# A two-layer graph network on one core: phases that end without GpSimd's drain, and two copies moved in the softmax phase's tail

## The chip, the cores and the metric

The kernel runs on one core of a Trainium2 chip. The core's engines are TensorE (PE in the profile; PEld is its weight load), VectorE (DVE), ScalarE (ACT), GpSimd (POOL) and SyncE (SP). The metric is the device time of one execution in microseconds (us). A trailing q (POOLq, ACTq) marks what an engine's instruction queue does itself: issuing transfers, branches, drains, semaphores.

## The reference

6,250 nodes carry 64 features, and 206,250 edges are sorted by the node they lead to. Two layers run one after the other, each on a layer norm and relu of the nodes, and each is added to the nodes:

```
m   = h[src] * (softplus(edge_attr_128 @ W1 + b1) @ W2 + b2) + edge_attr_64 @ W3 + b3
x   = x + segment_sum(m, dst)                              # layer 0
att = relu(concat(h[src], h[dst]) @ W_lin.T + b_lin)       # h is the layer norm and relu of the new x
ex  = exp(att - segment_max(att, dst)[dst])
den = segment_sum(ex, dst)
x   = x + segment_sum(ex / den[dst] * concat(h[src], h[dst]), dst) @ W_out.T + b_out   # layer 1
```

## The kernel before, in words

The edges are padded and dealt out so that partition p holds 1,612 edges in a row. Four phases follow one another, each a function with one `nc.Block()` that holds one program per engine; the four engine programs meet at the end of the block, and the next phase starts behind that meeting.

- `setup_phase` normalises the nodes and stores a table of them (h1_tab).
- `sum_phase` walks over 64 chunks of up to 26 edges per partition. GpSimd gathers one table row per partition with each indirect transfer (L405), the other engines work out the messages and scan them into running sums, and every chunk is stored (s1). At its end GpSimd gathers the sums of the first 12 node tiles (agg_early, L410).
- `node_phase` gathers the other 37 node tiles (agg, L704), normalises the nodes, builds a second table (tab2), scatters one row per node into v with 49 transfers (L710), and gathers one row per partition (open_row, L713) and the first 8 edges of layer 1 (L716).
- `softmax_phase` walks over 55 chunks of up to 31 edges per partition (the last one has 11): GpSimd gathers from tab2 (L956), TensorE forms the logits in `zb_ps` (L1246), and VectorE scans maxima, denominators and numerators into `units` (the parts `mx`, `den`, `num`). Denominators and numerators of a chunk lie side by side in `rows`, 64 columns each, and are stored to s2; the maxima are turned in `max_rows` and stored to `maxima`. Behind the chunks, GpSimd gathers one row per partition of the maxima (seg_m, L959) and of s2 (own_row, L962), and then the 49 node tiles of s2 (L966); VectorE divides them (L1206 to L1208), TensorE multiplies by W_out, and SyncE stores the result.

How a block ends: every engine but GpSimd executes a drain that also reports to a gather semaphore and then waits for a release; GpSimd executes a drain of its own, then waits until the four others have reported, and releases them. The profile puts this on the line of the phase's `with`: L174, L342, L678 and L875 for the four phases.

In the last chunk ScalarE has these steps behind its last exponential (L1007): `max_to_rows(CHUNKS2 - 1)` waits until the store of the chunk before has emptied `max_rows`, copies the maxima (L1018) and issues their store (L1020); `sums_to_rows` copies the denominators and then the numerators into `rows` (both L1013); `num_to_rows` issues their store (L1027). VectorE copies the last column of each part (tail, L1156) behind its last scan (L1139), and then fills `ends` (L106). ScalarE also turns the input of B, which `load_b` brings from v into `vin` (L982, L990).

Of the kernel before, what the change touches and what calls it, by code (L numbers as in the profile page):

```python
# [26 lines left out]
C = 64  # L27
# [30 lines left out]
SIZES2 = [K2] * 48 + [27, 23, 20, 17, 14, 12, 11]  # L58
CHUNKS2 = len(SIZES2)
STARTS2 = [sum(SIZES2[:k]) for k in range(CHUNKS2 + 1)]  # L60
# [4 lines left out]
BLOCKS = 4  # L65
# [106 lines left out]
def setup_phase(nc, d, s, m):  # L172

    with ExitStack() as ctx:  # L174
# [1 line left out]
        h1 = sb("h1", [P, NB, C])  # L176
        xc, sq = sb("xc1", [P, NB, C]), sb("sq1", [P, NB, C])
        stat = sb("stat1", [P, 2 * NB])
        block = ctx.enter_context(nc.Block())

        @block.sync
        def _(sp):
# [156 lines left out]
def sum_phase(nc, d, s, m):  # L339


    with ExitStack() as ctx:  # L342
# [6 lines left out]
        rows = sb("rows1", [P, K, C])  # L349
# [22 lines left out]
        def by_channel(tile, k, channels=C):  # L372
            wide = SIZES[k] + 1
            return tile[:, 0:channels * wide].rearrange("p (c t) -> p c t", t=wide)
# [1 line left out]
        msg_of = lambda k: by_channel(msg, k)  # L376
        run_of = lambda k: by_channel(run, k)
        mask_of = lambda k: by_channel(mask[k % 2], k, C // 4)
        block = ctx.enter_context(nc.Block())
        s1_rows = d.s1.rearrange("(p t) c -> p t c", t=T)  # L380
        v_rows = d.v.rearrange("(p t) c -> p (t c)", t=T)

# [291 lines left out]
def node_phase(nc, d, s, m, fetched):  # L674
# [3 lines left out]
    with ExitStack() as ctx:  # L678
# [14 lines left out]
        ends = sb("ends_in", [P, NB, P])  # L693
        ho = sb("ho", [P, NB, C])
        wo2 = sb("wo2", [C, C])
        block = ctx.enter_context(nc.Block())

        ring = [car[0], car[1], ab[0], ab[1]]

# [172 lines left out]
def softmax_phase(nc, d, s, m, fetched):  # L872


    with ExitStack() as ctx:  # L875
# [4 lines left out]
        vin = sb("vin", [P, K2, C])  # L880
        rows = sb("rows2", [P, K2, 2 * C])
        max_rows = sb("max_rows", [P, K2, C])
        UNIT = C * (K2 + 1)
        units = sb("units", [P, 8 * UNIT])
        b_run, mx, den, num = ([units[:, (2 * i + q) * UNIT:(2 * i + q + 1) * UNIT] for q in range(2)] for i in range(4))
# [12 lines left out]
        def by_channel(tile, k, channels):  # L898
            wide = SIZES2[k] + 1
            return tile[:, 0:channels * wide].rearrange("p (c t) -> p c t", t=wide)  # L900

        full = lambda pair, k: by_channel(pair[k % 2], k, C)
# [19 lines left out]
        res = rows[:, :, :].rearrange("p t c -> p (t c)")[:, 0:NB * C].rearrange("p (b c) -> p b c", c=C)  # L922
        nft = [wt[q][0:C + 1, :] for q in range(2)]
        turn, prod = pw, mask_ps
        block = ctx.enter_context(nc.Block())
        s2_rows = d.s2.rearrange("(p t) c -> p t c", t=T)
        v_rows = d.v.rearrange("(p t) c -> p t c", t=T)
        maxima_rows = d.maxima.rearrange("(p t) c -> p t c", t=T)

        @block.sync  # L930
        def _(sp):
            sp.dma_start(wb[0:C, :], d.wlin_t[C:2 * C, 0:C]).then_inc(s.wb_in, 16)
            sp.dma_start(wb[C:C + 1, :], d.b_lin[0:C].unsqueeze(0)).then_inc(s.wb_in, 16)
            sp.dma_start(wo[0:C, :], d.wout_t[0:C, :]).then_inc(s.wo_in, 16)
            sp.dma_start(wo[C:C + 1, :], d.b_out.unsqueeze(0)).then_inc(s.wo_in, 16)
            for i, k in enumerate(FETCHED2):
                if k >= G2:
                    sp.wait_ge(s.q_ready, BLOCKS * (k - G2 + 1))
                fetch_rows(nc, sp, m.row_at2, i, d.tab2, g[k % G2][:, K2 - 1, :], s.fetched2_in[k % G2])
            sp.wait_ge(s.max_stored, 16 * CHUNKS2)  # L940
            sp.wait_ge(s.rows2_stored, 16 * CHUNKS2)

            out = d.out.rearrange("(p b) c -> p b c", b=NB)
            for n, (b0, b1) in enumerate(END_SECTIONS):
                sp.wait_ge(s.res_ready, [e for _, e in QUADS].index(b1) + 1)
                sp.dma_start(out[:, b0:b1, :], res[:, b0:b1, :]).then_inc(s.out_stored, 16)
            sp.wait_ge(s.out_stored, 16 * len(END_SECTIONS))
# [22 lines left out]
        def _(act):  # L970
# [38 lines left out]
            def sums_to_rows(k, part, cols, copied):  # L1009
                act.wait_ge(s.sums_ready, 2 * BLOCKS * (k + 1))  # L1010
                if k:
                    act.wait_ge(s.rows2_stored, 16 * k)
                nc.scalar.copy(rows[:, 0:SIZES2[k], cols], full(part, k)[:, :, 1:].rearrange("p c t -> p t c")).then_inc(copied, 1)  # L1013

            def max_to_rows(k):
                if k:
                    act.wait_ge(s.max_stored, 16 * k)
                nc.scalar.copy(max_rows[:, 0:SIZES2[k], :], full(mx, k)[:, :, 1:].rearrange("p c t -> p t c")).then_inc(s.max_copied, 1)  # L1018
                act.wait_ge(s.max_copied, k + 1)
                act.dma_start(maxima_rows[:, STARTS2[k]:STARTS2[k + 1], :], max_rows[:, 0:SIZES2[k], :]).then_inc(s.max_stored, 16)  # L1020

            def num_to_rows(k):
                sums_to_rows(k, num, slice(C, 2 * C), s.num_copied)
                act.wait_ge(s.den_copied, k + 1)
                act.wait_ge(s.num_copied, k + 1)
                act.sem_inc(s.rows2_ready, 1)
                act.dma_start(s2_rows[:, STARTS2[k]:STARTS2[k + 1], :], rows[:, 0:SIZES2[k], :]).then_inc(s.rows2_stored, 16)  # L1027
# [6 lines left out]
            for k in range(CHUNKS2):  # L1034
                if k + 1 < CHUNKS2:
                    spread_mask(k + 1)
                weights(k, 0)
                if k:
                    sums_to_rows(k - 1, den, slice(0, C), s.den_copied)
                weights(k, 1)  # L1040
                if k:
                    num_to_rows(k - 1)
                weights(k, 2)
                if k:
                    max_to_rows(k - 1)
                weights(k, 3)
                if k + 2 < CHUNKS2:
                    turn_b(k + 2)
            max_to_rows(CHUNKS2 - 1)
            sums_to_rows(CHUNKS2 - 1, den, slice(0, C), s.den_copied)  # L1050
            num_to_rows(CHUNKS2 - 1)

            def exp_of(ap, n):
                act.wait_ge(s.exp_asked, n)
# [18 lines left out]
        def _(dve):  # L1073
# [70 lines left out]
            for k in range(CHUNKS2):  # L1144
# [7 lines left out]
                        sums(k, b - 1)  # L1152
                sums(k, BLOCKS - 1)

            for r, part in enumerate((mx, den, num)):
                ch.step(nc.vector.tensor_copy(m.tail2[:, r, :], full(part, CHUNKS2 - 1)[:, :, SIZES2[-1]]))  # L1156
            dve.wait_ge(s.soft_dve, ch.n)
# [369 lines left out]
def gnn_kernel(nc, x, src, src_fetched1, src_fetched2, dst_ext, dst_rows, rbf_t, ef_t, W1, b1, W2, b2, W3, b3, wlin_t, b_lin, wout_t,  # L1527
               b_out, out):
    d = Dram(nc, x, src, src_fetched1, src_fetched2, dst_ext, dst_rows, rbf_t, ef_t, W1, b1, W2, b2, W3, b3, wlin_t, b_lin, wout_t, b_out, out)
    with ExitStack() as ctx:  # L1530
        sb = lambda name, shape, dt=fp32: ctx.enter_context(nc.sbuf_tensor(name, shape, dt))
        s = Semaphores(lambda name: ctx.enter_context(nc.semaphore(name)))
        m = Resident(sb)
        with ExitStack() as early:
            m.early = Early(lambda name, shape, dt=fp32: early.enter_context(nc.sbuf_tensor(name, shape, dt)))
            setup_phase(nc, d, s, m)
            sum_phase(nc, d, s, m)
        fetched = sb("fetched", [P, G2 * K2, 2 * C])
        node_phase(nc, d, s, m, fetched)
        softmax_phase(nc, d, s, m, fetched)  # L1540
# [45 lines left out]
```

## Time and profile before

| what | value |
| --- | --- |
| time, median of 3 runs | 4243.2 us (4241.09 to 4243.44) |
| the profiled execution's own time | 4241.78 us |
| its span in the profile | 4239.8 us |
| busy share of the span | POOL 74%, DVE 64%, PE 54%, ACT 41% |
| granted TensorE clock, mean | 0.622 |

The span runs from the first to the last instruction of the profiled execution; its time is 1.98 us longer. A busy share is an average over four phases with different limits, so it doesn't say by itself which engine sets the end of a stretch. Each GpSimd instruction in the rows is the work of writing one transfer's descriptors, not the transfer itself.

### The profile page before, as it was taken

The page shows a single profiled execution, that of the slowest core. Times are in us where ns is not written, and L with a number is a line of the kernel's source. Part 1 is how long each engine was busy: PE and PEld are TensorE (multiplying, and loading weights), DVE is VectorE, ACT ScalarE, POOL GpSimd, SP SyncE. Part 2 cuts the span into 40 slices and gives each one's busy share as a digit, 9 for nine tenths or more (in the row PEclk, how much of TensorE's full clock was granted, in tenths as well). Part 3 has the DMA queues.
Part 4 walks back from the last instruction along what each step waited for, and adds up shares of the span by engine and source line. Part 5 has one row for each costly group of instructions (what it writes and reads, how often), then busy time and mean ns, then how long its engine had stood idle before and what let it go on. Part 6 is the DMA issues. An engine that isn't in the chain of part 4 may idle for free. (4 is left out here: it accounts for less than half of the span.)

```text
span 4239.8 us, 41979 instructions
## 1 busy us (share of the span) xinstructions
PE 2281.3 (54%) x6940; PEld 1204.4 (28%) x6940; DVE 2702.6 (64%) x4189; ACT 1723.3 (41%) x1957; POOL 3145.5 (74%) x3324
## 2 busy tenths in 40 slices
PE   4777777777777777666533333333333333333345
PEld 2434434444444434333521111111111111111123
DVE  6545554545544544445447778777887778877896
ACT  2222222222222222222125556555665556655572
POOL 5777777777777777777777777777777777777775
PEclk8656565665656666666556666665666666665656
DMA  5454454454454454454124544445444445444452
GB/s 180 154 175 156 148 182 154 148 171 165 148 174 163 148 177 160 149 167 141 42 85 141 169 169 162 160 147 169 169 159 158 152 169 169 159 155 154 161 179 84
DMA packets 194922, 654.37 MB, mean 154 GB/s; under 512 B 72994, under 2 KB 78169, under 8 KB 180188
## 3 DMA queue, kind: packets, MB, share of 16 engines
q10 hardware_dynamic: 69641, 476.37, 30.0%
q0 software_dynamic: 106080, 162.38, 15.6%
q1 hardware_dynamic: 18931, 12.95, 1.0%
q14 instruction: 213, 1.74, 0.1%
q8 instruction: 57, 0.93, 0.1%
HBM read 379.26 MB, written 272.16 MB: 154 GB/s over the span
## 5 line engine op out<-in xcount | busy, mean ns | idle before, releaser
L405 POOL DMA_INDIRECT h_src<-h_tab,sources x1582 | 1499.7, 948 | 507.1 <-issue 475.5
L956 POOL DMA_INDIRECT fetched<-tab,sources x1575 | 1486.2, 944 | 488.7 <-issue 480.0
L1246 PE MATMUL zb_ps<-fetched,ident 128*128 128x496 f32 (+7 forms) x440 | 408.7, 1020 | 1010.6 <-DMA fetched<-tab,sources 987.1
L439 PE MATMUL hw<-w_twice,soft 128*128 128x128 f32 x1612 | 529.1, 428 | 529.8 <-DVE msg L630 525.8
L606 DVE TENSOR_SCALAR zc<-z,b1h 128x512 f32<-128x512 f32 x248 | 161.3, 650 | 880.8 <-PE z L424 879.6
L439 PEld LDWEIGHTS hw<-w_twice,soft 128*128 128x128 f32 x1612 | 384.6, 295 | 904.1 <-issue 873.7
L509 ACT ACTIVATE lg<-zc 128x512 f32<-128x512 f32 x248 | 136.4, 550 | 1197.9 <-DVE zc L606 1066.4
L1114 DVE TENSOR_TENSOR_SCAN units<-mask,zb_ps 128x512 f32<-128x512 f32 (+7 forms) x220 | 255.5, 1162 | 390.4 <-PE zb_ps L1246 374.8
L441 PE MATMUL hw<-w_twice,edge 128*128 128x128 f32 x1612 | 473.0, 393 | 0.0
L1239 PE MATMUL zb_ps<-units,ident 128*128 128x496 f32 (+7 forms) x440 | 312.5, 803 | 244.2 <-DVE pw_ps L1118 238.8
L998 ACT ACTIVATE wt<-wt 128x496 f32<-128x496 f32 (+7 forms) x220 | 131.0, 595 | 754.3 <-DVE wt L1117 749.5
L441 PEld LDWEIGHTS hw<-w_twice,edge 128*128 128x128 f32 x1612 | 401.2, 305 | 0.0
L424 PE MATMUL z<-rbf,w1h 128*64 128x512 f32 x992 | 379.1, 860 | 40.3 <-DMA rbf<-in_rbf_t 38.8
L1013 ACT COPY rows<-units 128x1984 f32<-128x1984 f32 (+7 forms) x110 | 383.7, 3489 | 0.5 <-ACT max_rows L1018 0.5
L1246 PEld LDWEIGHTS zb_ps<-fetched,ident 128*128 128x128 f32 x440 | 89.9, 254 | 1016.4 <-DMA fetched<-tab,sources 992.8
L525 ACT COPY rows<-run 128x1664 f32<-128x1664 f32 (+1 forms) x64 | 214.5, 3351 | 258.7 <-DVE run L641 258.7
L627 DVE TENSOR_TENSOR msg<-h_src,hw 128x256 f32<-128x256 f32 x434 | 238.6, 550 | 68.8 <-DMA h_src<-h_tab,sources 64.0
L1104 DVE TENSOR_TENSOR_SCAN units<-mask_ps,units 128x512 f32<-128x512 f32 (+7 forms) x220 | 253.8, 1155 | 3.3 <-ACT units L990 3.3
L1136 DVE TENSOR_TENSOR_SCAN units<-wt,pw_ps 128x512 f32<-128x512 f32 (+7 forms) x220 | 253.1, 1151 | 0.0
L1239 PEld LDWEIGHTS zb_ps<-units,ident 128*128 128x128 f32 x440 | 106.1, 266 | 513.3 <-issue 512.2
L1139 DVE TENSOR_TENSOR_SCAN units<-wt,qs_ps 128x512 f32<-128x512 f32 (+7 forms) x220 | 249.8, 1136 | 0.0
L641 DVE TENSOR_TENSOR_SCAN run<-mask,msg 128x432 f32<-128x432 f32 (+3 forms) x256 | 242.6, 1009 | 2.2
(219 smaller groups left out, 3365.4 us busy)
## 6 DMA issues: line engine op xcount, KB each, us to landing
rbf<-in_rbf_t ACTq DMA_DIRECT2D x61, 1664.0 KB
s<-rows ACTq DMA_DIRECT2D x48, 1984.0 KB
h_src<-h_tab SPq DMA_DIRECT2D x3840, 0.2 KB
fetched<-tab SPq DMA_DIRECT2D x3712, 0.5 KB
edge<-in_ef_t ACTq DMA_DIRECT2D x61, 832.0 KB, 7.2
s<-rows ACTq DMA_DIRECT2D x61, 832.0 KB, 4.6
v<-zeros ACTq DMA_DIRECT2D x61, 832.0 KB
vin<-v ACTq DMA_DIRECT2D x48, 992.0 KB
```

Of the source, the lines that this page charges most:

```text
L405: nc.gpsimd.indirect_dma_start(g[k % 2][:, t, :], None, d.h1_tab, bass.IndirectOffsetOnAxis(m.sources[:, edge_at:edge_at + 1], 0)).then_in ...
L424: last = nc.tensor.matmul(z[n % 2][h * C:(h + 1) * C, 0:count * P], m.w1h[:, :], rbf[k % 2][:, col:col + count * P], start=True, stop=True)
L439: nc.tensor.matmul(out[:, at:at + P], soft[k % 2][:, col:col + P], m.w2_twice[:, :], start=(r == 0), stop=False, skip_group_check=True)
L441: nc.tensor.matmul(out[:, F0 + at:F0 + at + P], edge[k % 2][:, col:col + P], m.w3_twice[:, :], start=False, stop=False, skip_group_check=True)
L956: nc.gpsimd.indirect_dma_start(g[k % G2][:, t, :], None, d.tab2, bass.IndirectOffsetOnAxis(m.sources[:, edge_at:edge_at + 1], 0)).then_inc ...
L1013: nc.scalar.copy(rows[:, 0:SIZES2[k], cols], full(part, k)[:, :, 1:].rearrange("p c t -> p t c")).then_inc(copied, 1)
L1104: nc.vector.tensor_tensor_scan(run, flat(some(mask_ps[k % 2], k)), run, 0.0, ALU.mult, ALU.add).then_inc(s.b_ready, 1)
L1114: nc.vector.tensor_tensor_scan(flat(own), flat(some(mask[k % 2], k)), flat(logit), 0.0, ALU.mult, ALU.max).then_inc(s.mx_ready, 1)
L1136: nc.vector.tensor_tensor_scan(flat(full(den, k)[:, c, :]), flat(step), flat(share), 0.0, ALU.mult, ALU.add).then_inc(s.sums_ready, 1)
L1139: nc.vector.tensor_tensor_scan(flat(full(num, k)[:, c, :]), flat(step), flat(part), 0.0, ALU.mult, ALU.add).then_inc(s.sums_ready, 1)
L1239: nc.tensor.matmul(out[:, :, 1:], m.ident[:, :], full(b_run, k)[:, c, 1:], start=True, stop=False, skip_group_check=True)
L1246: nc.tensor.matmul(out[:, :, 1:], m.ident[:, :], g[k % G2][:, 0:SIZES2[k], c].rearrange("p t c -> p c t"), start=False, stop=True, skip_gr ...
```

## The change

All four blocks are built with `no_gpsimd_drain=True`. In the built program GpSimd's drain is then gone from each block's end; the four other engines keep theirs, but report in an instruction of their own behind it, and GpSimd still waits for the four reports and releases the others. In the softmax phase's last chunk ScalarE copies the maxima into `vin` in place of `max_rows`, and waits for the scan of the maxima in place of the store; VectorE copies the last chunk's numerators, and ScalarE only the denominators.

```
-        block = ctx.enter_context(nc.Block())                          # in each of the four phases
+        block = ctx.enter_context(nc.Block(no_gpsimd_drain=True))
...
             def max_to_rows(k):
-                if k:
+                last = k == CHUNKS2 - 1
+                into = vin if last else max_rows
+                if last:
+                    act.wait_ge(s.mx_ready, BLOCKS * CHUNKS2)
+                elif k:
                     act.wait_ge(s.max_stored, 16 * k)
-                nc.scalar.copy(max_rows[:, 0:SIZES2[k], :], full(mx, k)[:, :, 1:].rearrange("p c t -> p t c")).then_inc(s.max_copied, 1)
+                nc.scalar.copy(into[:, 0:SIZES2[k], :], full(mx, k)[:, :, 1:].rearrange("p c t -> p t c")).then_inc(s.max_copied, 1)
                 act.wait_ge(s.max_copied, k + 1)
-                act.dma_start(maxima_rows[:, STARTS2[k]:STARTS2[k + 1], :], max_rows[:, 0:SIZES2[k], :]).then_inc(s.max_stored, 16)
+                act.dma_start(maxima_rows[:, STARTS2[k]:STARTS2[k + 1], :], into[:, 0:SIZES2[k], :]).then_inc(s.max_stored, 16)
 
             def num_to_rows(k):
                 sums_to_rows(k, num, slice(C, 2 * C), s.num_copied)
+                store_sums(k)
+
+            def store_sums(k):
                 act.wait_ge(s.den_copied, k + 1)
                 act.wait_ge(s.num_copied, k + 1)
                 act.sem_inc(s.rows2_ready, 1)
...
             max_to_rows(CHUNKS2 - 1)
             sums_to_rows(CHUNKS2 - 1, den, slice(0, C), s.den_copied)
-            num_to_rows(CHUNKS2 - 1)
+            store_sums(CHUNKS2 - 1)
...
+            dve.wait_ge(s.rows2_stored, 16 * (CHUNKS2 - 1))
+            nc.vector.tensor_copy(rows[:, 0:SIZES2[-1], C:2 * C],
+                                  full(num, CHUNKS2 - 1)[:, :, 1:].rearrange("p c t -> p t c")).then_inc(s.num_copied, 1)
             for r, part in enumerate((mx, den, num)):
                 ch.step(nc.vector.tensor_copy(m.tail2[:, r, :], full(part, CHUNKS2 - 1)[:, :, SIZES2[-1]]))
```

On ScalarE, behind the last chunk's last exponential, these rows stood in a row before (an operation, its tiles and its shape, with the semaphores that it waits for):

```order
2343 L1007 ACTIVATE wt<-wt 128x16x11 [waits step_ready]
2344 L1018 COPY max_rows<-units 128x704 [waits max_stored]
2345 L1020 DMA maxima<-max_rows 128x704 [waits max_copied]
2346 L1013 COPY rows<-units 128x11x64 [waits rows2_stored,sums_ready] x2
2347 L1027 DMA s<-rows 128x1408 [waits den_copied,num_copied]
```

At the same place there stand now:

```order
2343 L1007 ACTIVATE wt<-wt 128x16x11 [waits step_ready]
2344 L1022 COPY vin<-units 128x704 [waits mx_ready]
2345 L1024 DMA maxima<-vin 128x704 [waits max_copied]
2346 L1013 COPY rows<-units 128x11x64 [waits rows2_stored,sums_ready]
2347 L1034 DMA s<-rows 128x1408 [waits den_copied,num_copied]
```

The copy of the maxima waits for VectorE's scans and no more for a store, and one of the two copies into `rows` has left ScalarE. On VectorE, behind the last scan of the numerators, the rows before were:

```order
3912 L1139 SCALAR_TENSOR_TENSOR units<-wt,qs_ps 128x192 [waits n_carry,q_ready]
3913 L1156 COPY tail<-units 128x64 [waits sums_ready]
3914 L1156 COPY tail<-units 128x64 x2
3915 L1161 MEMSET wt 1x512 [waits soft_dve]
3916 L1161 MEMSET wt 1x512
3917 L106 TENSOR_SCALAR units<-turn_node,carried 128x896 [waits max_copied]
```

And now they are:

```order
3912 L1146 SCALAR_TENSOR_TENSOR units<-wt,qs_ps 128x192 [waits n_carry,q_ready]
3913 L1163 COPY rows<-units 128x11x64 [waits rows2_stored,sums_ready]
3914 L1166 COPY tail<-units 128x64 x3
3915 L1171 MEMSET wt 1x512 [waits soft_dve]
3916 L1171 MEMSET wt 1x512
3917 L106 TENSOR_SCALAR units<-turn_node,carried 128x896 [waits max_copied]
```

One copy of 704 elements per partition now stands between the last scan and the copies of the tail, with a wait for the store of the chunk before.

## Rows read from the trace of the kernel before

**Rows 1.** Groups by line, GpSimd, 2158 to 4140 us: count | busy, mean ns | idle before
```profile
L956 POOL DMA_INDIRECT fetched<-tab,sources x1575 | 1486.2, 944 | 488.7 <-issue 480.0 <-POOLq L678 8.7
```
**Rows 2.** Instructions on L342, the sum phase's end: durations ns, first and last start us
```profile
L342 SPq DRAIN  x1: 7/7/7, 2017.3 to 2017.3; - x1
L342 POOLq DRAIN  x1: 15027/15027/15027, 2022.3 to 2022.3; - x1
```
**Rows 3.** Instructions on L678, the node phase's end: same columns
```profile
L678 SPq DRAIN  x1: 7/7/7, 2145.0 to 2145.0; - x1
...
L678 POOLq DRAIN  x1: 17772/17772/17772, 2153.8 to 2153.8; - x1
```
**Rows 4.** Timeline of GpSimd at both ends: start, duration us, [idle before]
```profile
2031.03 0.94 POOL L410 DMA_INDIRECT agg_early<-s,last_i  x1 [0.30 <-issue]
2038.23 0.94 POOL L704 DMA_INDIRECT agg<-s,last_i  x1 [6.26 <-POOLq L342]
...
2162.83 0.94 POOL L716 DMA_INDIRECT fetched<-tab,sources  x1 [0.31 <-issue]
2172.51 0.95 POOL L956 DMA_INDIRECT fetched<-tab,sources  x1 [8.73 <-POOLq L678]
```
**Rows 5.** Busy time of each engine, clock, DMA share and GB/s, by stretch
```profile
2033.10:2037.60 4.50, 0.00 (x0) 0.00 (x0) 0.00 (x0) 0.00 (x0) 0.00 (x0) 0.50 0.00 0
2165.00:2171.80 6.80, 0.00 (x0) 0.00 (x0) 0.00 (x0) 0.00 (x0) 0.00 (x0) 0.50 0.00 0
```
**Rows 6.** Groups by line, GpSimd, 2038 to 2163.8 us
```profile
L710 POOL DMA_INDIRECT v<-bd,start_i x49 | 51.0, 1040 | 14.9 <-issue 14.3 <-DVE bd L848 0.6
L704 POOL DMA_INDIRECT agg<-s,last_i x37 | 37.4, 1010 | 17.2 <-issue 11.0 <-POOLq L342 6.3
```
**Rows 7.** Instructions on L831, where VectorE first uses the gathers of L704
```profile
L831 DVE TENSOR_TENSOR agg<-agg,has x4: 484/848/952, 2074.4 to 2124.0; 128x768 f32<-128x768 f32 x2, 128x512 f32<-128x512 f32 x1, 128x320 f32<-128x320 f32 x1
```
**Rows 8.** Timeline of ScalarE and its queue (ACTq) in the last chunk
```profile
4153.69 0.34 ACT L1007 ACTIVATE wt<-wt 128x176 f32<-128x176 f32 x1
4155.06 1.42 ACT L1018 COPY max_rows<-units 128x704 f32<-128x704 f32 x1 [1.02 <-DMA maxima<-max_rows]
4156.93 2.78 ACT L1013 COPY rows<-units 128x704 f32<-128x704 f32 x2 [0.45 <-ACT max_rows L1018]
4159.80 0.33 ACTq L1027 DMA_DIRECT2D s<-rows  x1
```
**Rows 9.** Timeline of VectorE in the tail
```profile
4155.30 0.53 DVE L1139 TENSOR_TENSOR_SCAN units<-wt,qs_ps 128x192 f32<-128x192 f32 x1
4155.85 0.46 DVE L1156 COPY tail<-units 128x64 f32<-128x64 f32 x3
...
4171.33 0.23 DVE L1200 TENSOR_TENSOR delta<-delta,own_nf 128x64 f32<-128x64 f32 x1
4175.75 3.35 DVE L1206 RECIPROCAL fetched<-fetched 128x512 f32<-128x512 f32 x1 [4.19 <-DMA fetched<-s,last_i]
```
**Rows 10.** Timeline of GpSimd in the tail
```profile
4159.48 0.94 POOL L959 DMA_INDIRECT seg_m<-maxima,first_i  x1 [20.82 <-DMA maxima<-max_rows]
4163.23 0.94 POOL L962 DMA_INDIRECT own_row<-s,first_i  x1 [2.81 <-DMA s<-rows]
...
4226.06 0.94 POOL L966 DMA_INDIRECT fetched<-s,last_i  x1 [0.30 <-issue]
```
**Rows 11.** Instructions on L875, the softmax phase's end
```profile
L875 POOLq DRAIN  x1: 21593/21593/21593, 4211.5 to 4211.5; - x1
```
**Rows 12.** Timeline of GpSimd beside VectorE in the node phase
```profile
2038.96 4.46 DVE L106 TENSOR_SCALAR ends_in<-turn_node,carried 128x896 f32<-128x896 f32 x7
2039.49 0.97 POOL L704 DMA_INDIRECT agg<-s,last_i  x1 [0.32 <-issue]
...
2078.57 0.96 DVE L160 TENSOR_TENSOR h<-xc 128x768 f32<-128x768 f32 x1
2078.71 1.63 POOL L704 DMA_INDIRECT agg<-s,last_i  x1 [0.30 <-issue]
```

More of the change, by code:

```diff
@@ L378, in sum_phase @@
         mask_of = lambda k: by_channel(mask[k % 2], k, C // 4)
-        block = ctx.enter_context(nc.Block())
+        block = ctx.enter_context(nc.Block(no_gpsimd_drain=True))
         s1_rows = d.s1.rearrange("(p t) c -> p t c", t=T)
@@ L695, in node_phase @@
         wo2 = sb("wo2", [C, C])
-        block = ctx.enter_context(nc.Block())
+        block = ctx.enter_context(nc.Block(no_gpsimd_drain=True))
         ring = [car[0], car[1], ab[0], ab[1]]
@@ L924, in softmax_phase @@
         turn, prod = pw, mask_ps
-        block = ctx.enter_context(nc.Block())
+        block = ctx.enter_context(nc.Block(no_gpsimd_drain=True))
         s2_rows = d.s2.rearrange("(p t) c -> p t c", t=T)
```

## The prediction

> **What bounds the kernel now.** I read the groups of instructions by line first. In the softmax phase GpSimd works through 1,575 gathers of 944 ns, and the idle time ahead of them is 480.0 us of issue, 0.30 us each, and one single gap of 8.7 us [rows 1]. So GpSimd never waits for anybody in this phase: its gathers, one every 1.25 us, set the time at which each later instruction runs, and whatever lets the first one start earlier moves the phase as a whole. The node phase looks the same: 49 scatters and 37 gathers with only issue time ahead of them, 0.6 us put down to VectorE (in two gaps no longer than the usual 0.30 us), and one gap of 6.3 us [rows 6]. Both gaps lie where phases meet.
>
> Next I looked at what GpSimd's queue does in the two gaps, in the instructions listed by line. At the end of the sum phase its queue begins a drain at 2022.3 us that lasts 15.03 us, to 2037.3 [rows 2]; at the end of the node phase one begins at 2153.8 and lasts 17.77 us, to 2171.6 [rows 3]. The timeline says what ran meanwhile: the sum phase's last gather starts at 2031.03 and ends at 2031.97, the node phase's last at 2162.83 and 2163.77 [rows 4]. So the queue had passed the last transfer's instruction 9.6 and 9.9 us before GpSimd had worked it off, and the drain holds on for another 5.4 and 7.8 us after that. In 2033.1 to 2037.6 and in 2165.0 to 2171.8 no engine works and no DMA engine moves a byte [rows 5]: nothing but the drain is pending. SyncE had ended its own drain at 2017.3 and 2145.0 [rows 2, 3], and GpSimd's is the last thing that holds the release.
>
> Third I read the tail. ScalarE's last exponential starts at 4153.69 and takes 0.34 us, then the copy of the maxima waits until 4155.06 for the store that still reads `max_rows`; the two copies into `rows` follow at 4156.93 and take 2.78 us together, and the store of the sums goes out at 4159.80 [rows 8]. GpSimd's gather of own_row starts 3.43 us after that, at 4163.23, and its 49 last gathers, the last row of that group among them, follow back to back until 4226.06 [rows 10]. That store is thus on the path that sets the end.
>
> **The change part by part.** *The drains.* Without its drain GpSimd's queue waits only for the four reports, and these are in by 2017.3 and 2145.0, before its queue comes by. It releases the others at about 2022.4 and goes on handing gathers to the work still queued. The next phase's first gather then follows the last one of this phase at the usual 0.30 us: 2032.27 in place of 2038.23. This gives back 6.26 − 0.30 = 5.96 us at the first end and 8.73 − 0.30 = 8.43 us at the second, 14.39 us together. At the second end the queue also waits for the scatters into v; it comes past that wait at 2153.8 with the 8 gathers of L716 still to run, some 10 us of cover for a meeting that took 0.9 us from the drain's end to the next gather (2037.33 to 2038.23, 2171.6 to 2172.51). If that cover were not usable and GpSimd had to run dry first, each gap would keep 0.9 us in place of 0.30: 14.39 − 2 × 0.6 = 13.2 us, my lower bound for the ends.
>
> What is late next? The other engines start the node phase 14.9 us earlier (2022.4 against 2037.3), its gathers only 5.96 us. VectorE's first use of L704's gathers moves from 2074.4 to 2059.5; the 12 gathers that it needs end at 2032.3 + 12 × 1.25 = 2047.3, which leaves them 12 us to land, and the later uses, up to 2124.0 − 14.9 = 2109.1, lie behind the last of the 37 gathers altogether [rows 7]. So VectorE and the scatters that wait for it keep their lead, and GpSimd stays the bound. In the softmax phase everything that follows is paced by landings of gathers, and shifts with them.
>
> The setup phase's end keeps its time: GpSimd had nothing left there. At the end of the softmax phase the drain runs from 4211.5 to 4233.1 [rows 11], inside a span that goes to 4239.8: off the path before, so it's worth nothing. The other engines' reports cost one more instruction at each end, which I put at nothing: they are in long before GpSimd, except at the setup phase's end, where it may cost a twentieth of a microsecond.
>
> *The maxima through `vin`.* `vin` was last read by the last turning of B, long before, so the copy can start when the exponential is over, at 4154.03 in place of 4155.06: 1.03 us. It ends at 4155.45; with the 0.45 us that lay between this copy and the next [rows 8] ScalarE is free at 4155.90. The denominators need VectorE's last scan, which ends at 4155.83 [rows 9]: ready just in time. So the copy of denominators runs from 4155.90 to about 4157.3 (half of 2.78 us).
>
> *The numerators on VectorE.* No row shows this copy on VectorE. From below: the 7 fills of 896 elements take 4.46 us [rows 12], 0.64 us each, so 704 elements take 0.5 us. From above: ScalarE's own 1.42 us for 704 elements [rows 8]. I take 0.8. It starts where the tail copies started, 4155.85, and ends between 4156.4 and 4157.3, under ScalarE's denominators at every price. The store goes out at 4157.3 + 0.09 = 4157.4 in place of 4159.80: 2.4 us. The maxima's own store goes out 1.03 us sooner, and with it the gather of seg_m, 4158.45 in place of 4159.48 [rows 10]; it's over before own_row's gather, now due at 4163.23 − 2.4 = 4160.8, and doesn't hold it up. If the two copies slow each other by a tenth the gain is 2.2, if ScalarE's copy starts behind the exponential as early as the engine overlaps them, 2.5. What is queued behind VectorE's copy is late by 0.8: the difference of own_row's quotient ends at 4172.4 instead of 4171.56 [rows 9]. TensorE needs it only behind the first division, whose gathers come 2.4 us earlier: 4175.75 − 2.4 = 4173.3. Covered, with 0.9 us to spare, and still covered at 1.42.
>
> Sum: 5.96 + 8.43 + 2.4 = 16.8 us of 4241.78, so 4225.0 us for an execution like the profiled one. The median shown lies 1.4 us above that one; from 4243.2 the sum gives 4226.4 us.
>
> **The rivals.** *VectorE holds GpSimd off: slower.* A gather beside a VectorE operation with two operands in SBUF took 1.63 us (2078.71, beside L160), one beside the fills of L106 0.97 us instead of 0.94 [rows 12]. The node phase's 37 gathers and 49 scatters average 1010 and 1040 ns [rows 6], some 5 us above 0.94 and 0.98 each. VectorE and GpSimd now meet at other places, 9 us apart from before. Each new meeting costs up to 1.63 − 0.94 = 0.69 us: 25 of them eat up the 16.8 us, and 37 make the kernel slower by 0.2%, about 4252 us. Against it: GpSimd was busy beside all of VectorE's node phase before too, so a shift trades meetings and adds few. The Trainium skill, "SBUF — State Buffer", section "SBUF: two separate sides", says that GpSimd can't write descriptors while VectorE runs an fp32 copy from SBUF to SBUF. By that rule the 4.46 us of fills and VectorE's new copy would cost GpSimd their full length wherever they met a gather newly, 4.46 + 0.8 = 5.3 of the 16.8 us: 4231.7 us. The 0.97 us row beside the fills doesn't bear out a full stop, so the rule gets no more than a part of this rival's chance.
>
> *The gap isn't the drain's.* If the 5.4 and 7.8 us are GpSimd's own clearing up behind a run of transfers, due at any meeting, the gaps stay, and only the tail pays: 4243.2 − 2.4 = 4240.8 us, no change. For it: no DMA moves then, so nothing outside explains the length. Against it: within a phase GpSimd passes semaphore waits with only 0.30 us between gathers [rows 1].
>
> *The clearing up is paid at the end.* The third drain ended 6.1 us behind its last gather (4233.1 against 4227.0 [rows 10, 11]). If the launch's own end collects that, behind the span, the time is 6.1 us above the sum: 4232.5.
>
> *More than the sum.* Starting others early could also shorten GpSimd's long gathers in the node phase, by at most their 5 us: down to 4221.
>
> **How the numbers follow.** The forecast has 0.72; payment at the end 0.10; gap not the drain's 0.10; more than the sum 0.05; slower 0.03. A difference of 0.2%, 8.5 us, is about what a measurement of this kernel can tell from no change. The forecast, the late payment and the larger gain are faster: 0.87; the gap that stays is within 0.2%: 0.10; slower 0.03. The forecast's own range is 4223 to 4229: the least gain, 13.2 + 2.2 = 15.4 us, gives 4227.8, the sum 4226.4, and the three runs shown spread over 2.4 us. For 8 in 10 I reach to the late payment, 4221 to 4233.
>
> **What would show it.** Right: the lines of the block ends have no drain of GpSimd, and the others are released near 2022 and 2148; the first gathers of L704 and of the softmax phase stand 0.30 us behind their predecessors; the store of the sums goes out 2.4 us sooner behind the last scan, and VectorE's copy ends before ScalarE's. Wrong: a gap of over a microsecond ahead of either gather, a first division that waits for VectorE, or a time that lies more than 2 us above the span.

## The result and the profile after

The changed kernel takes 4228.66 us (median of 7 runs, 4227.30 to 4232.41) beside 4243.1 us for the kernel before on the same chip: 14.4 us less, ratio 0.9968, interval [0.9958, 0.9978]. The forecast was 4226.4 us, 16.8 us less, within 4221 to 4233. What the forecast took from the drains and from the store came in the places that it named, and its sum was 2.4 us too large; the rest of this document is about those 2.4 us.

The execution profiled with these runs was the slowest of the seven (4232.41 us, and its loop of L956 alone took 2.4 us longer than that of another execution: 1488.6 against 1486.2 us). The rows below are from a second profile of the same kernel, an execution of 4228.17 us with a span of 4226.1 us. New line numbers: L1022 to L1034 are the steps of ScalarE that were L1018 to L1027, L1146 is the last scan (L1139), L1163 VectorE's copy, L1216 the first division (L1206).

Timeline of GpSimd at the two ends (start, duration, unit, line, what, and the idle time ahead with what ended it), which answers to [rows 4]:

```profile
2031.99 0.94 POOL L410 DMA_INDIRECT agg_early<-s,last_i  x1 [0.30 <-issue]
2033.24 0.94 POOL L704 DMA_INDIRECT agg<-s,last_i  x1 [0.30 <-issue]
...
2158.66 0.94 POOL L716 DMA_INDIRECT fetched<-tab,sources  x1 [0.30 <-issue]
2159.91 0.94 POOL L956 DMA_INDIRECT fetched<-tab,sources  x1 [0.30 <-issue]
```

Both gaps are gone to the hundredth that was forecast: 0.30 in place of 6.26 and 8.73 us. The instructions on the lines of the two ends (durations in ns, first and last start in us), beside [rows 2, 3]:

```profile
L342 POOLq EVENT_SEMAPHORE  x2: 17/17/17, 2023.0 to 2023.1; - x2
...
L342 SPq DRAIN  x1: 7/7/7, 2018.0 to 2018.0; - x1
...
L678 POOLq EVENT_SEMAPHORE  x2: 17/17/17, 2149.7 to 2149.7; - x2
```

GpSimd's queue has no drain there any more. It passes the meeting in a tenth of a microsecond, at 2023.0 and 2149.7, while GpSimd itself still works on the old phase's gathers until 2032.93 and 2159.60. Next the groups of GpSimd's instructions in the node phase and the softmax loop (count | busy us, mean ns | idle us before):

```profile
L710 POOL DMA_INDIRECT v<-bd,start_i x49 | 49.7, 1014 | 14.9 <-issue 14.9
L704 POOL DMA_INDIRECT agg<-s,last_i x37 | 39.5, 1067 | 11.3 <-issue 11.3
L410 POOL DMA_INDIRECT agg_early<-s,last_i x12 | 11.7, 972 | 12.1 <-DMA s<-rows 8.7 <-issue 3.4
...
L956 POOL DMA_INDIRECT fetched<-tab,sources x1575 | 1486.2, 944 | 480.3 <-issue 480.3
```

Against [rows 1, 6], L956 has lost its 8.7 us of idle time and nothing else. But the means of the node phase have moved: L704 from 1010 to 1067 ns, L710 from 1040 to 1014. Last the tail, all engines in one timeline, which answers to [rows 8 to 10]:

```profile
4141.15 0.35 ACT L1007 ACTIVATE wt<-wt 128x176 f32<-128x176 f32 x1
4141.40 1.41 ACT L1022 COPY vin<-units 128x704 f32<-128x704 f32 x1
...
4142.76 0.53 DVE L1146 TENSOR_TENSOR_SCAN units<-wt,qs_ps 128x192 f32<-128x192 f32 x1
4142.84 0.33 ACTq L1024 DMA_DIRECT2D maxima<-vin  x1
4143.33 1.43 ACT L1013 COPY rows<-units 128x704 f32<-128x704 f32 x1 [0.52 <-DVE units L1146]
4143.33 0.83 DVE L1163 COPY rows<-units 128x704 f32<-128x704 f32 x1
...
4144.88 0.33 ACTq L1034 DMA_DIRECT2D s<-rows  x1
...
4145.32 0.94 POOL L959 DMA_INDIRECT seg_m<-maxima,first_i  x1 [19.23 <-DMA maxima<-vin]
...
4149.01 0.94 POOL L962 DMA_INDIRECT own_row<-s,first_i  x1 [2.75 <-DMA s<-rows]
...
4161.60 3.35 DVE L1216 RECIPROCAL fetched<-fetched 128x512 f32<-128x512 f32 x1 [1.76 <-DMA fetched<-s,last_i]
...
4211.81 0.94 POOL L966 DMA_INDIRECT fetched<-s,last_i  x1 [0.30 <-issue]
```

The maxima are copied right behind the exponential, VectorE's copy (0.83 us) lies under ScalarE's denominators, and the store goes out 1.59 us behind the last scan's end, where it had been 3.97 [rows 8, 9]. The first division still waits for its gathers, not for VectorE. (The copy of the denominators waited 0.52 us for the last scan, so the scan and no longer ScalarE sets when the store can go out.) But own_row's gather now starts 4.13 us behind that store, not 3.43 [rows 8, 10].

One row more of the kernel before, the first gather of L410 in GpSimd's timeline, closes the ledger:

```profile
2017.28 0.94 POOL L410 DMA_INDIRECT agg_early<-s,last_i  x1 [8.19 <-DMA s<-rows]
```

| stretch, from start to start | before | after | change |
| --- | --- | --- | --- |
| beginning to L410's first gather (not touched) | 2017.28 | 2017.92 | +0.64 |
| to L956's first gather | 155.23 | 141.99 | −13.24 |
| to the store of the sums | 1987.29 | 1984.97 | −2.32 |
| to own_row's gather | 3.43 | 4.13 | +0.70 |
| to the last gather of L966 | 62.83 | 62.80 | −0.03 |
| to the end of the span | 13.74 | 14.29 | +0.55 |
| span | 4239.8 | 4226.1 | −13.7 |

The first line varies between executions (2017.0 to 2021.9 in the profiles of all kernels here, none of which changes that stretch's work). The other losses are three: 13.24 where the gaps gave 14.39, so 1.15 us around the node phase (1.1 below), 0.70 us behind the store, and 0.55 us at the end. Together they are the 2.4 us that the forecast had too much.

### The profile page after: what moved, and what is told of

It is laid out like the page before. It is cut to its first block and busy times, and to the rows that moved or that the text cites. A ratio compares the mean times of both kernels' runs of the same rounds, so it can differ in the third digit from the quotient of the medians.

```text
span 4230.4 us, 41991 instructions
## 1 busy us (share of the span) xinstructions
PE 2267.0 (54%) x6940; PEld 1196.1 (28%) x6940; DVE 2704.2 (64%) x4190; ACT 1722.0 (41%) x1956; POOL 3151.6 (74%) x3324
## 3 DMA queue, kind: packets, MB, share of 16 engines
q14 instruction: 213, 1.74, 0.1%
## 5 line engine op out<-in xcount | busy, mean ns | idle before, releaser
L956 POOL DMA_INDIRECT fetched<-tab,sources x1575 | 1488.6, 945 | 480.4 <-issue 480.1
L1146 DVE TENSOR_TENSOR_SCAN units<-wt,qs_ps 128x512 f32<-128x512 f32 (+7 forms) x220 | 250.0, 1136 | 0.0
```

The source lines that it names most:

```text
L956: nc.gpsimd.indirect_dma_start(g[k % G2][:, t, :], None, d.tab2, bass.IndirectOffsetOnAxis(m.sources[:, edge_at:edge_at + 1], 0)).then_inc ...
L1146: nc.vector.tensor_tensor_scan(flat(full(num, k)[:, c, :]), flat(step), flat(part), 0.0, ALU.mult, ALU.add).then_inc(s.sums_ready, 1)
```

## The experiments

Unless it is said otherwise, times are medians of 5 to 11 runs against 4242.71 us (first group) and 4242.33 us (second group) for the kernel before on the same chip.

**The changed kernel again, and its two halves.** No edit in the first; the four `no_gpsimd_drain=True` alone in `drains`; the edits of the tail alone in `tail`; and in `node_end` only

```
# node_phase
-        block = ctx.enter_context(nc.Block())
+        block = ctx.enter_context(nc.Block(no_gpsimd_drain=True))
```

> The changed kernel once more, for a second profile. Its first profile lost 2.3 us in the sum phase (first gather of agg_early at 2019.62 instead of 2017.28) and 2.4 us over the 1,575 gathers of the softmax phase, both places that the change doesn't touch. Theory S (these vary from execution to execution): this profile has other values at both, by a microsecond or more, and the time is 4227 to 4230 us. Rival P (the change itself makes gathers longer, 945 in place of 944 ns, and the sum phase later): both come out as in the first profile, within 0.5 us. Rival Q (the store of the sums is slowed by the maxima's store that now lies nearer ahead of it): 4.1 us from the store's issue to own_row's gather again, against 3.43 before; under S it falls back to 3.4.

> Only the four blocks' ends are changed, the tail is that of before. Drain theory: both gaps ahead of GpSimd's first gathers are 0.30 us, the gain is 5.96 + 8.43 = 14.4 us less what new meetings of VectorE and GpSimd cost (1 us in the first profile of the changed kernel): 13 to 14.4 us, 4229 to 4230 us. If the drains' gain is smaller than their gaps because something is paid later, the gain is under 11 us. The tail from the last scan to the sums' store stays 3.97 us, and from the store to own_row's gather 3.43 us under rival Q.

> Only the two edits of the tail, all drains as before. Sum of the prediction: the store of the sums 1.57 us behind the last scan's end in place of 3.97, so 2.4 us, 4240.7 us. Rival Q: own_row's gather comes 4.1 us behind the store and not 3.43, so the gain is 1.7 us. Rival W (both gains of the tail are hidden by later work): no gain. Both drains stay, 15.0 and 17.8 us, and both gaps of 6.3 and 8.7 us.

> The drain is gone at the node phase's end alone. Drain theory: the gap ahead of L956 falls from 8.73 to 0.30 us, gain 8.4 us, 4234.7 us; the gap ahead of L704 stays 6.26 us and VectorE and GpSimd meet in the node phase as before (L704 at 1010, L710 at 1040 ns). Rival (each drain's clearing up is work that comes due at the next drain): the gain is smaller, and the drain at the end of the softmax phase holds on for more than the 6.1 us that it lasted behind its last gather.

Measured: again 4228.13 us (ratio 0.9965 [0.9951, 0.9978]), drains 4229.05 (0.9967 [0.9955, 0.9979]), tail 4242.27 (0.9998 [0.9989, 1.0007]), node_end 4233.62 (0.9979 [0.9970, 0.9988]). The ends carry the gain: 13.7 us for the four, and 9.1 for the node phase's alone, where its gap gave 8.43. In the second profile of the changed kernel the loop of L956 is back at 944 ns and the first gather of L410 at 2017.92 us, so Rival P falls; the 4.13 us behind the store stay, as Rival Q had it, and up to here `drains` (3.43) and `tail` (4.29) fit that rival too. In `node_end` the drain at the softmax phase's end still holds on for 6.1 us behind its last gather, so nothing came due there. L704 and L710 keep their 1010 and 1040 ns in it; in `drains` they have the 1067 and 1014 of the changed kernel, so the 1.1 us come with one of the other ends. The tail's edits alone are worth 0.4 us, which can't be told from nothing; in that profile the store does go out 1.59 us behind the last scan, but own_row's gather follows it after 4.29 us, the scan itself came 1.25 us later behind the last gather of L956 than before, and from own_row's gather (1.34 us long, not 0.94) to the last one of L966 it took 0.5 us more. Why the scan was late is open.

**The sum phase's end alone, and the outer two ends.** The same one-line edit in `sum_phase` (`sum_end`), or in `setup_phase` and `softmax_phase` (`outer_ends`).

> GpSimd's drain is gone at the sum phase's end alone; everything else is the kernel before. Theory M (the gap goes as forecast, and VectorE's moved work takes part of it back): the gap of 6.26 us ahead of the first gather of L704 falls to 0.30, but the stretch of L410, L704 and L710 grows by about 1.1 us without that gap, as in the four-drain kernel; the gap of 8.73 us at the node phase's end stays; 4242.7 - 6.0 + 1.1 = 4237.9 us. Rival E (the growth of that stretch comes with the drain at the node phase's end, or from the setup end): the stretch stays as before and the time is 4236.7 us. Rival N (a gap that goes here only comes back at the node phase's end): 8.73 grows by up to 6 us and the time stays at 4242 to 4243 us.

> GpSimd's drain is gone at the ends of the setup phase and of the softmax phase; the sum and the node phase keep theirs. Theory of the forecast (both worth nothing): 4242.7 us within 0.6 us, and 12.83 us from the last gather's end to the end of the span as before. Rival E (the end of the program pays when its drain is gone, as the 13.4 and 14.2 us there in the changed and the four-drain kernel could be read): 13.4 to 14.2 us there, and 4243.3 to 4244.1 us. Rival T (those 0.6 and 1.4 us are TensorE's clock, which rises at another place of the last sections): the distance follows the granted clock of the last two sections and not the drain, so 12.8 us with the clock of before, and more only where the last section but one starts at half clock.

Measured: sum_end 4238.73 us (0.9992 [0.9983, 1.0001]), outer_ends 4243.07 (1.0 [0.9991, 1.0009]). With the sum phase's drain gone, L410, L704 and L710 have 970, 1067 and 1013 ns: Theory M's growth of 1.1 us without any other edit, so Rival E falls. By the times alone neither kernel can be told from the kernel before; the rows can. The total lies 0.8 us above the expectation, and the trace has something that no theory had: the drain left at the node phase's end became longer. Instructions on L678 and GpSimd's timeline of `sum_end`:

```profile
L678 POOLq DRAIN  x1: 19260/19260/19260, 2149.2 to 2149.2; - x1
```

```profile
2169.32 0.94 POOL L956 DMA_INDIRECT fetched<-tab,sources  x1 [10.20 <-POOLq L678]
```

19.26 us where it was 17.77 [rows 3], 9.3 behind the last gather's end where it was 7.8, with the gap at 10.20. What sets a drain's length beyond the queued work is open; a part of Rival N's effect thus exists, 1.5 us of it. The outer ends are worth nothing, as forecast, and their kernel ends 12.8 us behind its last gather's end, as before: the drain's absence at the last end is not what costs 0.55 us.

**What goes with it: TensorE's clock.** The chain that ended last leaves the gathers 13 us ahead of the last one, in the changed kernel as before, and then goes mostly through TensorE. From this chain before, and in the changed kernel's second profile (start, duration us), the last landing on it and the first two matmuls behind:

```profile
4214.28 2.59 DMA fetched<-s,last_i
...
4221.75 1.41 PE pw_ps L1268 x2
```

```profile
4200.12 2.50 DMA fetched<-s,last_i
...
4207.50 1.97 PE pw_ps L1278 x2
```

Busy time of PE, PEld, DVE, ACT and POOL, then the granted clock, DMA share and GB/s, in the 8 us that begin 6 us ahead of the last gather of L966; before, the changed kernel again, `drains` and `outer_ends`:

```profile
4220.06:4228.06 8.00, 6.31 (x29) 4.31 (x30) 4.75 (x8) 1.16 (x2) 5.42 (x6) 0.79 0.29 82
```

```profile
4205.81:4213.81 8.00, 6.31 (x25) 3.97 (x25) 4.75 (x8) 1.02 (x2) 5.42 (x6) 0.62 0.28 82
```

```profile
4208.00:4216.00 8.00, 6.32 (x20) 3.80 (x20) 4.75 (x8) 0.58 (x1) 5.42 (x6) 0.57 0.28 82
```

```profile
4221.45:4229.45 8.00, 6.31 (x30) 4.31 (x31) 4.74 (x8) 1.16 (x2) 5.42 (x6) 0.79 0.28 82
```

TensorE is busy for 6.3 us in each, but at 0.79 (part of the time at 2.4 GHz, part at 1.2) it gets 29 or 30 matmuls done, at 0.62 only 25, at 0.57 only 20. The distance from the last gather's end to the span's end follows: 12.8, 13.4, 14.2 and 12.8 us. It is the same work, met at another place by a clock that rises and falls in the last sections. The five profiles of kernels that keep one or both of the inner drains end after 12.8 us, the nine of kernels without them after 12.9 to 14.2. The one of the nine with 12.9 (`num_only`, below) has 0.79 and 29 matmuls in these 8 us, so the distance goes with the clock and not with the drains. No run changes the clock alone, and what decides where it falls was not settled.

**VectorE's work moved back, and GpSimd run dry.** Two kernels made from the changed one. `late_vector`, at the start of VectorE's node phase:

```
+            dve.wait_ge(s.agg_in[0], 16 * EARLY)
```

and `dry`, behind the last gathers of GpSimd's node phase:

```
+            pool.wait_ge(s.gather2_in[0], 16 * EARLY2)
```

> The changed kernel, and VectorE starts the node phase only when the 12 gathers of L410 have landed (one wait for them ahead of its first instruction there), some 8 us later than in the changed kernel. Theory M (meetings of VectorE's work with GpSimd's gathers cost the 1.1 us that the node phase lost): L410 falls from 972 to 945 ns, 0.3 us for the 12 of them, and L704 from 1067 towards the 1010 ns of before, up to 2.1 us for the 37, while L710 rises towards 1040 ns, 1.2 us for the 49; 1.1 us less than the changed kernel in sum: 4227.0 us. Rival R (the node phase's gathers are longer because the queue runs on without a break, whatever VectorE does): the means stay at 972, 1067 and 1015 ns and the time at 4228.1 us. Rival L (VectorE's later start makes the scatters of L710 wait): a wait for VectorE of some us shows ahead of L710, and the time is 4230 us or more.

> The changed kernel, and at the node phase's end GpSimd's queue first waits until its last 8 gathers of L716 have landed, so that GpSimd comes to the meeting with nothing left, and still without a drain. Theory C (what closed the gap is the work still queued, and a meeting of an idle GpSimd costs its landing and the 0.9 us from the release to the next gather): 2.5 us of landing and 0.9 us in place of 0.30, a gap of 3.4 us, 3.1 us above the changed kernel: 4231.2 us. Rival F (an idle GpSimd still clears up for the 5 to 8 us that the drain held on behind the last gather): a gap of 8 us or more, 4236 us. Rival O (the cover was not needed): 0.3 to 0.9 us behind the landing only where the others wait too, 4228 to 4229 us.

Measured: late_vector 4227.89 us (0.9965 [0.9951, 0.9978]), dry 4230.57 (0.9972 [0.9961, 0.9983]). Groups of GpSimd's instructions in `late_vector`:

```profile
L710 POOL DMA_INDIRECT v<-bd,start_i x49 | 50.9, 1039 | 14.9 <-issue 14.6 <-DVE bd L849 0.3
L704 POOL DMA_INDIRECT agg<-s,last_i x37 | 37.9, 1025 | 11.3 <-issue 11.3
L410 POOL DMA_INDIRECT agg_early<-s,last_i x12 | 11.3, 945 | 11.6 <-DMA s<-rows 8.2 <-issue 3.4
```

All three means go back towards [rows 6] when VectorE alone starts later, so it is the meetings (Theory M; Rival R falls, and no wait of Rival L's size shows). Half of the 1.1 us comes back, 0.6, as L704 stays at 1025 ns; the time can't resolve that. The timeline of the changed kernel again shows single meetings:

```profile
2024.16 1.19 POOL L410 DMA_INDIRECT agg_early<-s,last_i  x1 [0.30 <-issue]
...
2024.55 4.40 DVE L106 TENSOR_SCALAR ends_in<-turn_node,carried 128x896 f32<-128x896 f32 x7
...
2025.66 0.99 POOL L410 DMA_INDIRECT agg_early<-s,last_i  x1 [0.30 <-issue]
2026.95 0.95 POOL L410 DMA_INDIRECT agg_early<-s,last_i  x1 [0.30 <-issue]
...
2055.01 0.96 DVE L160 TENSOR_TENSOR h<-xc 128x768 f32<-128x768 f32 x1
2055.15 1.64 POOL L704 DMA_INDIRECT agg<-s,last_i  x1 [0.30 <-issue]
```

A gather beside the two-operand L160 takes 1.64 us, 0.70 over its 0.94, as in [rows 12]. VectorE works through the nodes in five sections, and the third is the one that changed sides. Its start and the last gather of L704, in the kernel before and then in the changed one:

```profile
2085.64 0.94 POOL L704 DMA_INDIRECT agg<-s,last_i  x1 [0.30 <-issue]
...
2090.97 0.95 DVE L831 TENSOR_TENSOR agg<-agg,has 128x768 f32<-128x768 f32 x1
```

```profile
2076.50 0.95 DVE L831 TENSOR_TENSOR agg<-agg,has 128x768 f32<-128x768 f32 x1
...
2082.75 0.94 POOL L704 DMA_INDIRECT agg<-s,last_i  x1 [0.31 <-issue]
```

So three sections of VectorE now meet L704's gathers, where two did, and one section less meets L710's scatters: L704 lost 2.1 us, L710 won 1.3, L410 lost 0.3. Why the section costs gathers more than scatters is open. Beside the 4.40 us of fills the first three of four gathers lose 0.25 (this one had started ahead of the fills), 0.05 and 0.01 us. The Trainium skill, "SBUF — State Buffer", section "SBUF: two separate sides", has GpSimd locked out for the whole of a VectorE operation that starts first, when it has two inputs in SBUF and GpSimd's operation reads SBUF, or when it is an fp32 copy from SBUF to SBUF. The row of L160, which starts 0.14 us ahead of the gather, agrees in kind (0.70 of its 0.96 us); the rows of the fills, which are fp32 tensor-scalar operations and not copies, don't show a lockout.

In `dry` GpSimd comes to the node phase's end with nothing left, and without a drain:

```profile
2157.76 0.94 POOL L716 DMA_INDIRECT fetched<-tab,sources  x1 [0.30 <-issue]
2161.64 0.94 POOL L957 DMA_INDIRECT fetched<-tab,sources  x1 [2.93 <-issue]
```

The gap is 2.93 us, a landing and a release; Theory C's 3.4 was 0.5 too much. It is 2.6 us more than in the changed kernel, and the time is 2.4 us above. So of the 8.73 us before, 2.9 would be the price of an emptied queue, 5.8 the drain's own, and there is no clearing up by GpSimd without it (Rival F falls). The work still queued hides the 2.9.

**The 0.70 us behind the store.** `nudge` gives VectorE 8 more instructions at the start of the softmax phase; `both` has this and the wait of `late_vector`; `num_only` copies the last maxima through `max_rows` again:

```
# nudge, both
-            ch.step(nc.vector.memset(no_weight[:, :], 0.0))
+            for a, b in zip(range(9), (*range(1, 9), CB)):
+                ch.step(nc.vector.memset(no_weight[:, a:b], 0.0))
# num_only
-                last = k == CHUNKS2 - 1
-                into = vin if last else max_rows
+                last = False
+                into = max_rows
```

> The changed kernel with 8 more instructions of VectorE at the start of the softmax phase (one small fill in 9 pieces; off the path), which put each later instruction of VectorE 8 places further on in its program. Theory I (the 0.70 us that the wait between the store of the sums and own_row's gather grew by is a fetch of instructions, 8 KB, that falls into the store's data and holds up one DMA engine's part of it; VectorE's fetches come once in 128 of its instructions): the fetch comes some 8 instructions earlier, about 2 us, which is ahead of the store's data; own_row's gather starts 3.43 us behind the store instead of 4.13, and the time is 0.7 us less, 4227.4 against 4228.1. Rival Q (the store of the maxima, 2.05 us ahead instead of 3.30, slows the store of the sums): 4.13 us and 4228.1 us, wherever the fetch falls. Rival F (the fetch is another engine's): it stays 1.06 us behind the store, and so do 4.13 us and 4228.1 us.

> The changed kernel with the 8 more instructions of the kernel above, and with VectorE's later start in the node phase. If the two effects add up (own_row's gather 3.43 us behind the store, and 129.15 us for L410 to L710 in place of 129.74): 0.7 + 0.6 = 1.3 us less than the changed kernel, 4226.8 us. If the end takes it back (TensorE's clock, which left 13.39 to 14.22 us from the last gather to the end of the span in kernels of the same kind, against 12.83): 4227 to 4228 us, with 13.6 us or more there. Rival: no more than one of the two, 4227.4 us.

> The changed kernel with the last maxima copied through max_rows again, so only VectorE's copy of the numerators is left of the edits to the tail. The forecast's terms: the copy of the maxima waits for the store again and ends 1.03 us later, the denominators' copy follows it, and the sums' store goes out 2.62 us behind the last scan, between the 3.98 us of before and the 1.59 us of the changed kernel; the two stores are as close as in the changed kernel, about 1.93 us. Theory I: own_row's gather 3.43 us behind the store if VectorE's fetch falls ahead of the store's data (it would come about 0.03 us behind the store's issue, so it does). Rival Q (the maxima's store so close ahead is what slows it): 4.1 us. Time about 1.0 us above the changed kernel with Q, 0.3 us with I.

DMA between the store's issue and own_row's gather: the slices' GB/s (40 equal slices), then packets, MB and share by queue. First the changed kernel again, 4144.88 to 4149.01 us:

```profile
GB/s 0 0 0 0 0 0 0 0 655 164 625 273 491 327 436 382 382 491 382 436 382 491 164 600 164 55 0 94 119 154 40 55 0 20 0 0 0 0 0 0
...
q10 hardware_dynamic: 144, 0.72, 43.8%
...
q14 instruction: 1, 0.01, 1.1%
```

and `nudge`, 4152.86 to 4156.21 us:

```profile
GB/s 34 34 0 34 34 34 0 0 0 67 740 269 471 471 134 672 403 336 538 202 538 471 134 807 202 471 538 67 538 538 0 0 0 0 0 0 0 0 171 147
...
q10 hardware_dynamic: 150, 0.74, 54.5%
```

In the changed kernel one packet of instructions (8 KB, as the page has 213 of them with 1.74 MB; 1.1% of 16 engines' 4.13 us, so 0.7 us of one engine) lies in the store's stretch, and the store ends in a trail of 20 to 154 GB/s, as if one engine's part were late. In `nudge` the packet is gone from there (it lies at 4151.6 to 4152.6 us, in the store of the maxima), the store ends without a trail, and own_row's gather follows it sooner:

```profile
4152.86 0.33 ACTq L1034 DMA_DIRECT2D s<-rows  x1
...
4156.20 1.00 POOL L962 DMA_INDIRECT own_row<-s,first_i  x1 [0.86 <-DMA s<-rows]
```

3.34 us in place of 4.13, with the maxima's store as close ahead as in the changed kernel: Theory I, and both rivals fall. The fetch moved with VectorE's instructions, so it is VectorE's. All 14 profiles agree: own_row's gather starts 4.12 to 4.29 us behind the store in the five in which a fetch lies 1 to 3 us behind the store's issue (`tail` among them), and 3.34 to 3.45 in the nine others. `num_only`, in which the fetch comes within the first microsecond behind the store's issue, says the same from another side (timeline):

```profile
4150.70 0.53 DVE L1146 TENSOR_TENSOR_SCAN units<-wt,qs_ps 128x192 f32<-128x192 f32 x1
...
4153.89 0.33 ACTq L1034 DMA_DIRECT2D s<-rows  x1
...
4157.26 1.14 POOL L962 DMA_INDIRECT own_row<-s,first_i  x1 [1.91 <-DMA s<-rows]
```

Its store goes out 2.66 us behind the scan's end (2.62 expected) and own_row's gather 3.37 us behind the store. Of the 2.38 us by which the store moves, `vin` thus gives 1.1 and VectorE's copy 1.3. (`num_only` was run once, at 4236.21 us, so nothing is read from its time.)

> The kernel with VectorE's 8 more instructions and its later start in the node phase once more, since on the chip of its first run the long gather loops of every kernel, the kernel before too, took some 8 us longer in most executions. If the two effects add up: 129.15 us for L410 to L710 in place of 129.74, own_row's gather 3.34 us behind the store in place of 4.13, and 1.4 us less than the 4228.1 us of the changed kernel, 4226.7 us, with an end of 13.35 us as in its first run. If the clock of the last sections takes it back: 13.6 to 14.2 us at the end and 4227 to 4227.6 us. Rival (neither shows in the time): 4228.1 us.

`nudge`, `both`, `num_only` and the second run of `both` were measured on other chips, on which the kernel before took 4250.68 and 4249.85 us (the long loops are longer, L956 946 ns a gather instead of 944 in most of these profiles), so only ratios are compared: nudge 0.9962 [0.9948, 0.9975], both 0.9962 [0.9948, 0.9975], and the same for its second run, beside 0.9965 [0.9951, 0.9978] for the changed kernel. In the traces of `both` own_row's gather is 3.34 us behind the store, and L410, L704 and L710 have 945, 1025 and 1039 ns. Its end takes 13.3 us in one profile and 14.2 in the other. So both effects add up, 0.6 and 0.8 us, each in its stretch; but in the first profile 0.4 us go back into the last gathers, from L410's first gather to L966's last it is 0.9 us less, and the times can't tell it from the changed kernel.

## Why the prediction was right, and where it was off

- *The gaps are the drain's.* Shown, step by step: 0.30 us at both ends, the others released while GpSimd still works; leaving out the four drains alone gave 13.7 us. The cover matters as written: without it 2.93 us would stay, more than the 0.9 of the lower bound, which had forgotten the landing.
- *VectorE and the scatters keep their lead.* Right; the first use of L704's gathers came at 2059.9 us, and no wait for VectorE is left ahead of L710. But that the later uses "lie behind the last of the 37 gathers altogether" was a wrong reading: the second use, 2090.97 − 14.9 = 2076.1, lies ahead of the end that the forecast's own 1.25 us a gather give, 2032.3 + 37 × 1.25 = 2078.5. It cost no wait, but it hid the section that would newly run beside the gathers.
- *"A shift trades meetings and adds few."* This is the step that failed. The argument counted meetings and not which kind meets which: the earlier VectorE work trades scatters for gathers (2.1 us lost, 1.3 won, and 0.3 lost in L410), at 1.1 us net. The forecast had it in a rival at nothing or at 17 us, and not as a term.
- *The tail, 2.4 us.* The store moved by 2.38, VectorE's copy took 0.83 where 0.8 was taken, and stayed covered. But "on the path that sets the end" was carried on from the store to own_row as if the distance of 3.43 us were fixed. It grew by 0.70, as the store came to lie under one fetch of instructions, so the term is worth 1.7 us in the profile. The times show 0.9 us between the four drains alone and the changed kernel, and 0.4 between the kernel before and `tail`, neither of them clear of noise.
- *The end.* No term, +0.55 us in this profile (0.1 to 1.4 in the nine without inner drains), and it goes with TensorE's clock. The setup and softmax ends are worth nothing, as forecast.
- *The rivals.* Nothing is paid at the launch's end: time less span is 2.07 us, where it was 1.98. The sign of being wrong, "more than 2 us above the span", was set inside the spread, as executions of the kernel before lie 1.86 to 2.16 us above theirs; the 6.1 us of that rival are not there. The gap that stays and the larger gain did not come.

4226.4 + 1.1 + 0.7 + 0.55 = 4228.8 us, against 4228.66 measured. That the terms of one profile meet the median to a tenth is luck: the end alone differs by 1.3 us between profiles.

## What to carry to other kernels

Two of the four drains here held a phase's end 5.4 and 7.8 us beyond the last gather that they waited for, and the other two cost nothing; look in the timeline for stretches in which no engine and no transfer works, and for what GpSimd still has queued when its queue arrives. Price a shift of work by the pairs that will then run side by side, and don't carry a transfer's time over as fixed when its start moves: here 3.43 us became 4.13. The sum of the gains was not reached here: a seventh of it went to meetings, one fetch and the end, which goes with the clock.

## What was not expected of the hardware

- One 8 KB fetch of instructions inside a store of 704 KB made the gather behind it 0.7 us later, and 8 small instructions of VectorE much earlier removed that.
- The drain at one block end lasted 17.77 us where the phase before ended with a drain, and 19.26 us where it did not, with the same 8 gathers queued ahead of it.
- The same last sections took 12.8 to 14.2 us with the granted clock at 0.79 to 0.57.
